# Graph attention with pairwise bias: three engines' shares of a step are moved

### Which function is being tuned?

```python
h = (x @ W.T).reshape(n, H, D)                       # x normalised, relu; n 4096, H 8, D 32
logits = leaky_relu(e_l[:, None, :] + e_r[None, :, :], 0.2)
curv_pair = abs(curv_feats[:, None, :] - curv_feats[None, :, :])   # 4096 x 4096 x 6
curv_bias = einsum('ijf,hf->ijh', curv_pair, Wc)
logits = where((adj > 0)[:, :, None], logits + gate * curv_bias, -1e9)
attn = softmax(logits, axis=1)
out = einsum('ijh,jhd->ihd', attn, h)
```

### Which lines change?

VectorE adds up six heads (2 to 7) in `wsum` instead of four. ScalarE makes 13 of the 16 differences of a half instead of 10, three after each exponential and four after the last, and VectorE 3 instead of 6. On TensorE the two remaining heads, 0 and 1, are summed as four matmuls of 256 columns side by side, where there were four of 512. The order of the heads becomes 4 to 7, 2, 3, 0, 1. At the end of a row tile TensorE sums six rows of `wsum` instead of four, and the outputs' denominators are picked from other places. To make room, `att` uses a bank of `ot`, so that VectorE waits for all turned outputs before it reads the first, and one of the two `aux` buffers lies in `j_part`.

```diff
@@ -845,7 +845,9 @@
     NCH = G2 // CG
     IB2 = IT2 // P
     HALF = G2 // 2
-    ON_ACT = 10
+    ON_ACT = 13
+    ADDED = 6
+    HB = BANK // 2
     OUT = 4
     s_in = [sem(f"aux_in{k}") for k in range(AR)]
     s_m = [sem(f"edges_in{k}") for k in range(2)]
@@ -865,16 +867,19 @@
         cj, ci, gwr, gate, coef = pair["tiles"]
         constants, all_in = pair["loaded"]
         rowf = sb("rowf", [P, 2, nh, IT2])
-        aux = sb("aux", [P, AR, nh * (d + 1)])
+        aux_own = sb("aux", [P, nh * (d + 1)])
+        aux_spare = keep["j_part"][:, 1:3].rearrange("p k b h -> p (k b h)")
+        aux = [aux_own[:], aux_spare[:, 0:nh * (d + 1)]]
         ot = sb("ot", [P, 4, BANK])
         den = sb("den", [P, 4, IB2, nh])
-        att = sb("att", [P, 2, F])
+        att = ot[:, 3, :].rearrange("p (b f) -> p b f", f=F)
         xr = sb("xr", [P, IB2, F])
-        wsum = sb("wsum", [P, nh // 2, IT2])
+        wsum = sb("wsum", [P, ADDED, IT2])
 
         w = x[:].rearrange("p (k b) f -> p k (b f)", k=2).rearrange("p k (h n) -> p k h n", h=nh)
         x_rows = pair["x_rows"].rearrange("(b p) f -> p b f", p=P)
         knee = keep["j_part"][:, 0]
+        order = (4, 5, 6, 7, 2, 3, 0, 1)
         block = ctx.enter_context(nc.Block())
 
         def after(it, t, k):
@@ -919,7 +924,7 @@
 
             def aux_in(it, t, k):
                 sp.wait_ge(s_pv, number(it, t, k) + 1)
-                sp.dma_start(aux[:, k % AR, :], layer["aux"][bass.ds(t * TJ + k, 1), :, :]
+                sp.dma_start(aux[k % AR], layer["aux"][bass.ds(t * TJ + k, 1), :, :]
                              .rearrange("a p c -> (a p) c")).then_inc(s_in[k % AR], 16)
 
             def rows_in(it, heads):
@@ -1013,7 +1018,7 @@
                 for c in range(NCH):
                     exp(it, t, k, c)
                     if more:
-                        differences(*target, k % 2, mine[2 * c:2 * c + 2] if c < NCH - 1 else mine[2 * c:])
+                        differences(*target, k % 2, mine[3 * c:3 * c + 3] if c < NCH - 1 else mine[3 * c:])
 
             act.wait_ge(constants, all_in)
             act.activation(ci[:], ci[:], ACT.Copy, scale=-1.0).then_inc(s_neg, 1)
@@ -1085,19 +1090,17 @@
                     rows = w[:, k % 2, h, :]
                     dve.scalar_tensor_tensor(rows, rowf[:, it % 2, h, :], knee[:, bass.ds(t * TJ + k, 1), h], rows,
                                              ALU.max, ALU.mult).then_inc(s_w, 1)
-                dve.wait_ge(s_w, n * nh + 4)
-                last_four = w[:, k % 2, 4:nh, :]
+                dve.wait_ge(s_w, n * nh + ADDED)
+                summed = w[:, k % 2, nh - ADDED:nh, :]
                 if k == 0 and isinstance(t, int) and t == 0:
                     if it > 0:
                         dve.wait_ge(s_summed, it)
-                    dve.tensor_copy(wsum[:], last_four).then_inc(s_ws, 1)
+                    dve.tensor_copy(wsum[:], summed).then_inc(s_ws, 1)
                 else:
                     dve.wait_ge(s_ws, n + 2)
-                    dve.tensor_tensor(wsum[:], wsum[:], last_four, ALU.add).then_inc(s_ws, 1)
+                    dve.tensor_tensor(wsum[:], wsum[:], summed, ALU.add).then_inc(s_ws, 1)
                 for r in todo:
                     difference(*target, half, r)
-
-            order = (4, 5, 6, 7, 0, 1, 2, 3)
 
             def evacuate(it):
                 dve.wait_ge(s_acc, it + 1)
@@ -1106,7 +1109,7 @@
 
             wide = [P, 2, nh, d]
             m4 = mean_v[:].rearrange("p (h d) -> p h d", h=nh).unsqueeze(1).broadcast_to(wide)
-            a4 = att[:].rearrange("p b (h d) -> p b h d", h=nh)
+            a4 = att.rearrange("p b (h d) -> p b h d", h=nh)
 
             def read_outs(it):
 
@@ -1118,17 +1121,18 @@
                     link(dve.tensor_scalar(den[:, 1, b], den[:, 0, b], 0.0, None, ALU.is_equal))
                     link(dve.tensor_tensor(den[:, 2, b], den[:, 0, b], den[:, 1, b], ALU.add))
                     link(dve.reciprocal(den[:, 3, b], den[:, 2, b]))
+                    dve.wait_ge(s_ot, it * 2 + 2)
                     dve.tensor_tensor(a4, turned, den[:, 3, b].unsqueeze(3).broadcast_to(wide), ALU.mult).then_inc(s_tp, 1)
                     dve.wait_ge(s_tp, it * 2 + r + 1)
                     dve.wait_ge(s_xi, it * 16 + 16)
-                    link(dve.tensor_tensor(xr[:, b], xr[:, b], att[:], ALU.add))
+                    link(dve.tensor_tensor(xr[:, b], xr[:, b], att, ALU.add))
 
             def add_means(it):
 
                 for r in range(2):
                     b = slice(2 * r, 2 * r + 2)
                     link(dve.tensor_tensor(a4, m4, den[:, 1, b].unsqueeze(3).broadcast_to(wide), ALU.mult))
-                    ins = dve.tensor_tensor(xr[:, b], xr[:, b], att[:], ALU.add)
+                    ins = dve.tensor_tensor(xr[:, b], xr[:, b], att, ALU.add)
                     if r == 0:
                         link(ins)
                 ins.then_inc(s_xa, 1)
@@ -1197,14 +1201,16 @@
                     if start and it > 0:
                         pe.wait_ge(s_eva, (it - 1) * 2 + half + 1)
                     for e in range(4):
-                        h = 4 * half + e
+                        h = order[4 * q + e]
+                        row = 32 * (h % 4)
                         pe.wait_ge(s_w, n * nh + 4 * q + e + 1)
-                        pe.matmul(ps[32 * e:32 * e + 32, OUT + half, :], aux[:, k % AR, (d + 1) * h:(d + 1) * h + d],
+                        pe.matmul(ps[row:row + 32, OUT + half, :], aux[k % AR][:, (d + 1) * h:(d + 1) * h + d],
                                   w[:, k % 2, h, :], start=start, stop=False, skip_group_check=True)
                 if start and it > 0:
                     pe.wait_ge(s_evd, (it - 1) * 2 + 1)
                 for e in range(4):
-                    ins = pe.matmul(ps[32 * e:32 * e + 32, OUT + 2, :], one_cols[:], w[:, k % 2, e, :],
+                    columns = slice(e % 2 * HB, (e % 2 + 1) * HB)
+                    ins = pe.matmul(ps[32 * e:32 * e + 32, OUT + 2, columns], one_cols[:], w[:, k % 2, e // 2, columns],
                                     start=start, stop=False, skip_group_check=True)
                 ins.then_inc(s_pv, 1)
                 return ins
@@ -1219,9 +1225,10 @@
                     for b in (2 * r, 2 * r + 1):
                         for p in range(2):
                             pe.transpose(ps[:, b, p * P:(p + 1) * P], ot[:, p, b * P:(b + 1) * P], ident[:])
-                        for p in range(2):
-                            ins = pe.matmul(ps[:, b, F + 4 * p:F + 4 * p + 4], ot[:, 2 + p, b * P:(b + 1) * P],
-                                            ident[:, 0:P:32], start=True, stop=True)
+                        pe.matmul(ps[:, b, F:F + 2], ot[:, 2, b * P:(b + 1) * P], ident[:, 32 * r:P:64], start=True, stop=True)
+                        pe.matmul(ps[:, b, F + 2:F + 6], ot[:, 3, b * P:(b + 1) * P], ident[:, 0:P:32], start=True, stop=True)
+                        ins = pe.matmul(ps[:, b, F + 6:F + 8], ot[:, 2, b * P:(b + 1) * P], ident[:, 32 - 32 * r:P:64],
+                                        start=True, stop=True)
                     ins.then_inc(s_ot, 1)
 
             def step(it, t, k):
@@ -1245,7 +1252,11 @@
                 if it > 0:
                     pe.wait_ge(s_evd, it * 2)
                 for e in range(4):
-                    ins = pe.matmul(ps[32 * e:32 * e + 32, OUT + 3, :], one_cols[:], wsum[:, e, :],
+                    pe.matmul(ps[32 * e:32 * e + 32, OUT + 3, :], one_cols[:], wsum[:, e, :],
+                              start=True, stop=False, skip_group_check=True)
+                for e in range(4):
+                    columns = slice((1 - e % 2) * HB, (2 - e % 2) * HB)
+                    ins = pe.matmul(ps[32 * e:32 * e + 32, OUT + 2, columns], one_cols[:], wsum[:, 4 + e // 2, columns],
                                     start=True, stop=False, skip_group_check=True)
                 ins.then_inc(s_summed, 1)
                 pe.wait_ge(s_pv, AR + (it + 1) * NB)
```

### What does the profiler show before the change?

One profiled execution on the slowest core, in us unless ns is written; L12 is line 12 of the kernel. 1 busy time (PEld: TensorE's weight loads), 2 busy tenths in 40 slices (PEclk: granted clock), 3 DMA queues, 4 the chain that ended last, 5 costly groups with the idle time before them and its releaser, 6 DMA issues. The chain is left out here.

```text
span 6119.8 us, 106870 instructions
## 1 busy us (share of the span) xinstructions
PE 5555.2 (91%) x37779; PEld 3060.3 (50%) x37779; DVE 5141.5 (84%) x6665; ACT 3155.4 (52%) x5360; POOL 25.9 (0%) x50
## 2 busy tenths in 40 slices
PE   5998699998799995799999999999999998599897
PEld 3444222223122223677777777777777776122222
DVE  6767688886788885799999998999999996699997
ACT  2001211112011113677777777777777774588886
POOL 0000000000000000000000000000000000000000
PEclk8999899998899997899999999999999998799999
DMA  4663456552655654544444444444444442443433
GB/s 139 187 187 111 170 201 215 210 190 92 236 202 197 222 188 105 80 55 68 57 65 59 59 64 54 71 55 71 55 71 53 54 57 50 153 131 105 130 100 101
DMA packets 403816, 714.12 MB, mean 117 GB/s; under 512 B 35793, under 2 KB 311857, under 8 KB 395313
## 3 DMA queue, kind: packets, MB, share of 16 engines
q1 hardware_dynamic: 387674, 602.30, 42.2%
q0 software_dynamic: 5760, 71.31, 3.0%
q10 hardware_dynamic: 10176, 37.75, 1.8%
HBM read 609.56 MB, written 101.68 MB: 116 GB/s over the span
## 5 line engine op out<-in xcount | busy, mean ns | idle before, releaser
L1188 PEld LDWEIGHTS ps<-pair_coef,l_att_diff 121*128 121x128 f32 x16384 | 1854.4, 192 | 245.2 <-issue 244.1
L1188 PE MATMUL ps<-pair_coef,l_att_diff 121*128 121x128 f32 x16384 | 1903.7, 277 | 35.6 <-DMA l_att_diff<-krow 27.0
L1086 DVE SCALAR_TENSOR_TENSOR x<-l_att_rowf,j_part,x 128x512 f32<-128x512 f32 x2048 | 1379.6, 746 | 215.9 <-ACT x L1002 213.1
L1002 ACT ACTIVATE x<-ps 128x1024 f32<-128x1024 f32 x1024 | 1045.3, 1021 | 608.7 <-PE ps L1188 608.7
L992 ACT ACTIVATE l_att_diff<-pair_cj,pair_ci 96x256 f32 (+1 forms) x2560 | 1120.9, 497 | 0.0
L654 DVE SCALAR_TENSOR_TENSOR l1a_att_w<-l1a_att_rowf,j_part,l1a_att_adj 128x1024 f32<-128x1024 f32 x512 | 621.8, 1279 | 97.1 <-PE ps L748 51.6
L654 DVE SCALAR_TENSOR_TENSOR l1b_att_w<-l1b_att_rowf,j_part,l1b_att_adj 128x1024 f32<-128x1024 f32 x512 | 621.9, 1279 | 92.5 <-PE ps L748 49.6
L654 DVE SCALAR_TENSOR_TENSOR l_att_w<-l_att_rowf,j_part,l_att_edges 128x1024 f32<-128x1024 f32 x512 | 623.7, 1280 | 16.2 <-DVE l_att_edges L647 10.8
L770 PE MATMUL ps<-l_att_w,l_att_aux 128*64 128x512 f32 x2048 | 500.2, 613 | 118.9 <-DVE l_att_w L654 116.2
L558 ACT ACTIVATE l_att_edges<-l_att_raw,j_part 128x1024 int8<-128x1024 f32 x512 | 547.8, 1151 | 93.9 <-DVE l_att_w L654 93.9
L1096 DVE TENSOR_TENSOR l_att_wsum<-l_att_wsum,x 128x2048 f32<-128x2048 f32 x248 | 566.6, 2285 | 0.0
(11 more groups left out here) (237 smaller groups left out, 3597.6 us busy)
## 6 DMA issues: line engine op xcount, KB each, us to landing
l_att_adj<-adj_t_dram SPq DMA_DIRECT2D x256, 512.0 KB, 3.6
l1a_att_adj<-adj_t_dram SPq DMA_DIRECT2D x128, 512.0 KB, 3.9
l1b_att_adj<-adj_t_dram SPq DMA_DIRECT2D x128, 512.0 KB, 3.7
l_att_diff<-less SPq DMA_DIRECT2D x128, 512.0 KB
l_att_aux<-aux SPq DMA_DIRECT2D x256, 132.0 KB, 4.8
l1a_att_arows<-adj_dram SPq DMA_DIRECT2D x16, 2048.0 KB, 9.3
less<-l1a_att_arows POOLq DMA_DIRECT2D x16, 2048.0 KB, 8.0
l1b_att_arows<-adj_dram SPq DMA_DIRECT2D x16, 2048.0 KB, 9.1
```

What stands on the lines that cost most here:

```text
L1002: act.activation(w[:, k % 2, :, c * P:(c + 1) * P].rearrange("p h (g i) -> p g h i", i=R), ps[:, 2 * (c % 2):2 * (c % 2) + 2, :].rearrange ...
L1086: dve.scalar_tensor_tensor(rows, rowf[:, it % 2, h, :], knee[:, bass.ds(t * TJ + k, 1), h], rows, ALU.max, ALU.mult).then_inc(s_w, 1)
L1188: ins = pe.matmul(ps[:, 2 * (c % 2) + g // 4, col:col + P], diff[0:KM, e, c * CG + g, (k % 2) * P:(k % 2 + 1) * P], coef[:, it % 2, c * CG ...
```

### How fast was the old version?

| | |
|---|---|
| time, median of 3 runs | 6120.36 us (6117.89 to 6120.52) |
| the profiled execution | 6121.42 us, span 6119.8 us |
| TensorE (PE) busy | 5555.2 us, 91% |
| VectorE (DVE) busy | 5141.5 us, 84% |
| ScalarE (ACT) busy | 3155.4 us, 52% |
| bias matmuls of layer 2, L1188 | 1903.7 us |
| weights, L1086, VectorE | 1379.6 us |
| exponentials, L1002, ScalarE | 1045.3 us |
| added weights, L1096, VectorE | 566.6 us |

### What was expected?

TensorE was taken to bound layer 2, its step falling from 10.05 to about 9.63 us: 256 x 0.43 = 110 us gained, less 13 us at the borders, with fuller engines costing little, gave 6026 us, range 6006 to 6062.

### Faster or slower?

New time over old: 0.9871, so faster.

The changed kernel takes 6037.91 us (median of 4 runs, 6034.25 to 6039.47), the kernel before 6119.12 us (4 runs, 6111.58 to 6120.52). The ratio is 0.9871, 95% interval 0.9855 to 0.9887: 81 us faster. From the first contraction of layer 2 to the last it is 2606.3 us before (2503.49 to 5109.82 us of the span) and 2524.4 us after (2499.38 to 5023.83), so all of the gain lies in this layer. A step is the work on one block of 128 columns; a border is the passage from one row tile to the next.

The account below looks back on a forecast made before the run.

Parts of the forecast that it names:

- The main cause: TensorE in layer 2: half columns halve the two passes of ones, 0.43 us less per step, 110 us over 256 steps.
- VectorE's step at 9.45 us: VectorE in layer 2: 9.16 us now, +1.1 for six heads, 0.83 saved by three differences fewer; just below TensorE's 9.63.
- ScalarE's step was put at 9.2 us: ScalarE in layer 2: 7.88 us now, three differences more at 0.438 us each make 9.2.
- Two buffers should absorb this lag: Bias block: two PSUM buffers hide ScalarE's about 2.2 us per chunk against TensorE's 1.85, so no time is lost.
- The feared stretch of the bias block: TensorE waiting for each PSUM buffer: block 3 x 0.35 us longer, step 10.7, kernel about 6280 us; slower given 0.04.
- 13 us: Borders of the seven later row tiles: estimated loss from VectorE's wait for both transpose halves and a fifth and sixth sum.
- The prediction's 2.64 us for a contraction: TensorE's steady step before the change: 10.05 us, of it 7.41 us bias matmuls and 2.64 us contraction.

### Why was the prediction right, and where a step of it was off?

**The main cause held.** The change makes the kernel faster because the two TensorE passes that sum the weights of two heads stream 256 columns instead of 512. A matmul of these passes takes 379 ns at the median, with 512 columns 592 ns (four of them run side by side and count once); two passes save 2 x 0.213 = 0.43 us of each of the 256 steps of layer 2, on an engine that is busy 498.8 of 500 us there. With everything else of the change kept and only the columns put back to 512, the kernel took 6144.21 us, against 6037.91: 106 us, where 256 x 0.43 is 110.

The Trainium skill ("TensorE: Matmul & The Clock Gate", section "Step-by-step: what each phase is for") has a matmul's time go by the columns that it streams. The trace agrees that fewer columns take less time; the price of these fp32 matmuls is 213 ns for 256 columns, 0.83 ns a column, where the page's one column per cycle would be, as an estimate at its 2.4 GHz, 0.42, and the measurement decides.

**VectorE and ScalarE fit, as argued.** The prediction put VectorE's step at 9.45 us, just below TensorE's 9.63. The addition of six heads took 3348 ns, three differences 0.87 us, and where VectorE doesn't wait, right behind a border of row tiles, its steps start 3806.71 - 3797.35 = 9.36 us apart:

```profile
3797.35 5.38 DVE L1091 SCALAR_TENSOR_TENSOR x<-l_att_rowf,j_part,x 128x512 f32<-128x512 f32 x8
...
3802.65 3.34 DVE L1101 TENSOR_TENSOR l_att_wsum<-l_att_wsum,x 128x3072 f32<-128x3072 f32 x1
...
3805.92 0.86 DVE L1072 TENSOR_SCALAR l_att_diff<-pair_cj,pair_ci 96x256 f32<-96x256 f32 x3
3806.71 5.37 DVE L1091 SCALAR_TENSOR_TENSOR x<-l_att_rowf,j_part,x 128x512 f32<-128x512 f32 x8
```

The margin is only 0.3 us a step. With VectorE keeping six differences instead of three its step became 10.15 us and the kernel took 6163.02 us, slower than before the change. The half columns are the gain, and ScalarE's larger share is the condition for it. The Trainium skill ("VectorE: DVE Perf Modes", section "The TRN2 errata") has (N + 151)/0.96 ns for an fp32 addition of two tensors; for N = 3072 that is an estimate of 3357 ns, and the trace agrees with 3348. ScalarE's step was put at 9.2 us; 455.27 us of work over the 500/9.66 steps of the stretch make 8.8, so it stays further below TensorE than forecast. (The prediction shared the work of before among 49 steps, where the stretch holds 500/10.05 = 49.8.)

**"Two buffers should absorb this lag" was nearly so.** With three differences between its exponentials ScalarE takes longer for a chunk of bias than TensorE does (3587.68 - 3585.57 = 2.11 us against 5.35/3 = 1.78), and the prediction trusted the two PSUM buffers to hide that. The feared stretch of the bias block, by 3 x 0.35 us, did not come, but a small one did: 186 of the 256 bias blocks take 7.37 to 7.39 us up to the contraction, where before the change nearly all took 7.34 or 7.35. That is 0.04 x 186 = 7 us which the prediction had at nothing. With two differences between the exponentials instead of three, at the same count, the block is back at 7.35 us and the step at 9.63. The trace of the changed kernel shows where it sits: in each of these blocks the only gap among the 64 weight loads is ahead of the 49th, the first of the fourth chunk, which waits for the second exponential to free its buffer. That exponential ends at 3587.68 + 1.01 = 3588.69 us, and the load starts 0.05 us later:

```profile
3588.74 0.19 PEld L1192 LDWEIGHTS ps<-pair_coef,l_att_diff 121*128 121x128 f32 x1
```

**The borders were sized too low.** The prediction allowed 13 us, an estimate, for VectorE's wait for both halves of the transposes and for two more sums. Over the steps at a border, the time above a plain step rose from 6.39 us (5 of the 7 borders of before have steps of about 11.24, 13.79 and 2.36 + 9.15 us against 10.05) to 8.83 us (5 of 7: 11.25, 15.70 and 2.01 + 8.76 us against 9.63): 2.44 us more at each of 7, 17 us. A step that shows as two numbers has its contraction in two pieces: there TensorE waits for VectorE's weights. The end of that wait, in the changed kernel and then in the kernel before:

```profile
3793.42 0.11 PEld L1207 LDWEIGHTS ps<-x,l_att_aux 128*32 128x32 f32 x1 [0.53 <-DVE x L1091]
```

```profile
3838.12 0.11 PEld L1202 LDWEIGHTS ps<-x,l_att_aux 128*32 128x32 f32 x1 [0.53 <-DVE x L1086]
```

So from the turned outputs to this wait VectorE sets the time of a border, in both kernels. Along the way through a border the 2.44 us come apart like this:

- 0.43 us is the second pair of passes over the added weights, in half columns (11.25 - 9.63 = 1.62, before 11.24 - 10.05 = 1.19).
- 0.84 us is VectorE's wait for the second half of the transposes: from its first read to its first division it takes 3772.03 - 3770.28 = 1.75 us, before 3817.00 - 3816.09 = 0.91. With that wait taken away the layer's stretch was 5.8 us shorter, 0.83 at each border.
- 0.45 us is longer turning ahead of VectorE's first read (3770.28 - 3768.39 = 1.89 us, before 3816.09 - 3814.65 = 1.44). A block of 128 rows takes about 0.84 us on TensorE (3769.15, 3769.99 us), before 0.62 (3815.18, 3815.80), for it now has three small matmuls for the denominators instead of two, and VectorE reads after two blocks.
- 0.28 us is VectorE's own step, which is longer with six heads to add: the weights of the second and the third step start 3787.99 - 3775.85 = 12.14 us apart, before 3832.68 - 3820.82 = 11.86.
- The remaining 0.4 us is a saving that does not come: one of TensorE's shorter contractions lies ahead of its wait for VectorE.

The prediction named the first two, 1.27 us a border or 9 us in all; the other three, some 8 us, it did not have, so that its 13 us came near 17 is in part luck. The wait of 0.87 us as it stands in the changed kernel:

```profile
3770.28 0.17 DVE L1120 COPY l_att_den<-ps 128x16 f32<-128x16 f32 x1 [4.17 <-PE ps L1230]
...
3770.90 0.25 DVE L1123 RECIPROCAL l_att_den<-l_att_den 128x16 f32<-128x16 f32 x1
3772.03 0.69 DVE L1125 TENSOR_TENSOR l_att_ot<-ps,l_att_den 128x512 f32<-128x512 f32 x1 [0.87 <-PE ps L1230]
...
3772.87 9.01 PE L1192 MATMUL ps<-pair_coef,l_att_diff 121*128 121x128 f32 x64 [0.94 <-DVE l_att_ot L1125]
```

TensorE's next bias block waits for that division, and all that VectorE does behind it comes later by the same time.

**The sum.** 110 us gained, 7 lost in the bias blocks and 17 at the borders make 86, and the first step of the layer is 1.1 us longer (12.32 us, before 11.19): 85 us, against 82 from first to last contraction and 81 for the kernel. The contraction's own 2.71 - 2.29 = 0.42 us in place of 0.43 takes off most of the rest. (The prediction's 2.64 us for a contraction came from the modelled end of the bias matmuls; from weight load to weight load it was 2.71.) The prediction was 94 us (6120 to 6026), and the measured time lies in its range; of the 13 us too many, 7 are the bias blocks, 4 the borders and 1 the first step.

### What carries over to other kernels?

When one engine is full over a whole stretch, count its passes: a cut in its own stream pays one for one, as 0.43 us a step did here, but only down to the next engine's step, which must be worked out with its waits taken off (VectorE's was 10.05 - 0.89 us before the change) and not read from its busy share. Check what makes room for the change at the borders as well: a buffer shared for space cost 0.87 us of waiting at each border, and a place in halves already used up gave it back without any space. A cut that lies ahead of a wait for another engine does not pay: 0.4 us of the saving was lost at each border that way.

### What did the runs show that was not expected?

- The same bias matmuls with the same three differences between the exponentials take 7.34 us in the steps written out at the ends of a row tile and 7.38 us in the rolled loop. Without a wait the first load of the fourth chunk comes 5.35 us after the block's start. In the loop the second exponential, which frees its buffer, ends 3587.68 + 1.01 - 3583.34 = 5.35 us after that start, and the load slips to 5.40 (3588.74 - 3583.34); in a written-out step the exponential ends 5.22 us after (3742.10 + 1.01 - 3737.89), and with two differences between 4.95 us after (3587.65 + 1.00 - 3583.70), and no load slips. The loop is dearer because its exponentials come some 0.13 us later: the first starts 3585.57 - 3583.34 = 2.23 us after the block, in the written-out step 3739.98 - 3737.89 = 2.09. What delays them was not taken apart.
- The trace put a wait of TensorE down to ScalarE for 17.7 us from 3500 to 4000 us, though that exponential wasn't needed there: it was the tail of the matmuls before.
- At 5 of the 7 borders of the changed kernel, and at 2 of the kernel before, the granted clock falls to the lower of its two levels for a while (0.50, or 1.2 of 2.4 GHz, from 3774 to 3776 us), behind TensorE's wait for the division. The bias block there takes 8.97 us (3772.84 to 3781.81), at the borders without the fall 7.92 (2819.39 to 2827.31). Yet a border takes the same time: with the fall its steps are 15.70 and 2.01 us, without it 14.65 and 3.07, and the sums are 17.71 and 17.72. TensorE then waits that much less for VectorE's weights. TensorE had waited as long at the borders without the fall (1.00 us ahead of 2819.39), so why the clock falls at some and not at others stays open.
